# Second scan of a four-layer kernel: direction sum by an accumulating DMA, low parts by TensorE and ScalarE, softplus steps spread over more units

### Which function is being tuned?

```
xz = xf @ W_in;  xp, z = xz[..., :DIN], xz[..., DIN:]
xs = concatenate([xp, xp[:, ::-1]])              # both directions of the 8 tokens
dts, Bs, Cs = split(xs @ W_x)
delta = softplus(dts @ W_dt + 2 * b_dt)
h_t = exp(delta_t * A) * h_(t-1) + (delta_t * u_t) * B_t     # 16 states for each channel
y_t = sum over states of h_t * C_t
y = (y1 + u*D) + reversed(y2 + u*D)              # then gate, projection, group norm, residual
```

### What was edited?

The sum of the two directions, `ahead += back`, leaves GpSimd's arithmetic and becomes a DMA that GpSimd issues and that accumulates in SBUF; `ahead` and `back` get four buffers instead of two, `cs` four instead of two, and the product with C comes two steps later. The low parts of B and C were made by VectorE as bank minus high part. Now TensorE adds the negated identity times the high part into the bank, and ScalarE copies the rest out. In the softplus, log(1 + e) with its correction e - ((1 + e) - 1), the values 1 + e and (1 + e) - 1 are made by ScalarE instead of by GpSimd, the buffer `relu` is merged into `delta`, and the steps are spread over k = 1 to 7 instead of k = 1 to 6. The lags of the later stages grow. A constant `negid` (negated identity, 128 x 128) is added to the constants of this layer. The diff of the scan:

```diff
-        relu, ex, ln, grown = (m.sb("s_" + t, [P, N]) for t in ("relu", "ex", "ln", "grown"))
+        ex, one, ln = (m.sb("s_" + t, [P, N]) for t in ("ex", "one", "ln"))
+        negid = m.sb("s_negid", [P, P], F32R)
         parts_b, parts_c, parts_d, parts_u = (m.sb("s_parts" + t, [P, 2, 2, N], F32R) for t in "bcdu")
         fore, aft = m.sb("s_fore", [P, 2, NPX, TOK]), m.sb("s_aft", [P, 2, NPX, TOK])
-        ahead, back, prod = (m.sb("s_" + t, [P, 2, 2 * N]) for t in ("ahead", "back", "prod"))
-        bs, cs = m.sb("s_bs", [P, 2, 2, N]), m.sb("s_cs", [P, 2, 2, N])
+        ahead, back = (m.sb("s_" + t, [P, 4, 2 * N]) for t in ("ahead", "back"))
+        prod = m.sb("s_prod", [P, 2, 2 * N])
+        bs, cs = m.sb("s_bs", [P, 2, 2, N]), m.sb("s_cs", [P, 4, 2, N])
         ps_d, ps_u, feed = (m.banks("s_p" + t, 1, (P, 2 * N))[0] for t in ("d", "u", "feed"))
         ps_m, ps_y = (m.banks("s_p" + t, 1)[0] for t in "my")
         ready, zeroed = (m.sem("s_" + t) for t in ("ready", "zeroed"))
 
-        xp_ps, xp_done, dt_ps, b_ps, c_ps, away_done, relu_done, ex_done, ln_done, grown_done, off_done, log_done, \
-            delta_done, du_done = (m.sem("s_" + t) for t in (
-                "xpps", "xpd", "dtps", "bps", "cps", "awayd", "relud", "exd", "lnd", "grownd", "offd", "logd",
-                "deltad", "dud"))
+        xp_ps, xp_done, dt_ps, b_ps, c_ps, away_done, relu_done, ex_done, one_done, ln_done, grown_done, off_done, \
+            log_done, delta_done, du_done, b_rest, c_rest = (m.sem("s_" + t) for t in (
+                "xpps", "xpd", "dtps", "bps", "cps", "awayd", "relud", "exd", "oned", "lnd", "grownd", "offd",
+                "logd", "deltad", "dud", "brest", "crest"))
         hi_d, hi_u, hi_b, hi_c, lo_d, lo_u, lo_b, lo_c = (
             m.sem("s_" + t) for t in ("hid", "hiu", "hib", "hic", "lod", "lou", "lob", "loc"))
-        d_ps, fore_done, aft_done, u_rep, fed, ahead_done, back_done, summed, prod_done, b_rep, b_copied, c_rep, \
+        d_ps, fore_done, aft_done, u_rep, fed, ahead_done, back_done, prod_done, b_rep, b_copied, c_rep, \
             c_copied, y_part, y_done = (m.sem("s_" + t) for t in (
-                "dps", "fored", "aftd", "urep", "fed", "aheadd", "backd", "summed", "prodd", "brepd", "bcop",
+                "dps", "fored", "aftd", "urep", "fed", "aheadd", "backd", "prodd", "brepd", "bcop",
                 "crepd", "ccop", "ypart", "ydone"))
+        summed = [m.sem("s_summed" + t) for t in "01"]
         aneg, a_on_vector, a_on_scalar = prepare_a(m, "s_", c, 2)
 
-        LAG_B, LAG_D, LAG_A, LAG_P, LAG_Y, LAG_E = 6, 7, 8, 9, 10, 11
+        LAG_B, LAG_D, LAG_A, LAG_S, LAG_P, LAG_Y, LAG_E = 7, 8, 9, 10, 12, 13, 14
         block = ctx.enter_context(nc.Block())
 
         def place(u):
@@ -929,7 +933,7 @@
 
         @block.tensor
         def _(pe):
-            pe.wait_ge(ready, 4)
+            pe.wait_ge(ready, 5)
 
             def spread(bank, sel, parts):
                 for part in range(2):
@@ -948,6 +952,11 @@
                     for i in range(2):
                         mm = spread(ps_u[:, i * N:(i + 1) * N], 2 * (2 * j + i) + g, parts_u[:, half])
                     mm.then_inc(u_rep, 1)
+                if k in (3, 4) and live(s, UNITS):
+                    pe.wait_ge((hi_b, hi_c)[k - 3], gi + 8)
+                    pe.matmul(ps_m[:], negid[:], (parts_b, parts_c)[k - 3][:, par, 0], start=False, stop=True,
+                              skip_group_check=True).then_inc((b_rest, c_rest)[k - 3], 8)
+                if live(p, UNITS):
                     if v % 8 == 0:
                         pe.wait_ge(lo_d, p + 8)
                     wait(pe, fore_done, p)
@@ -1039,16 +1048,20 @@
                 rates = ps_d[:].rearrange("p (n t) -> p n t", t=TOK)
 
                 def states(i):
-                    second, buf = w % 2, w % 4 // 2
+                    second, buf = w % 2, w % (4 + 4 * (w % 2)) // 2
                     if live(q, UNITS):
                         act.wait_ge((b_rep, c_rep)[second], q - second + i + 1)
                         if second:
-                            wait(act, prod_done, q - 3)
+                            wait(act, prod_done, q - 7)
                         else:
                             wait(act, fed, q - 2)
                         act.activation((bs, cs)[second][:, buf, i], ps_m[:],
                                        ACT.Copy).then_inc((b_copied, c_copied)[second], 1)
 
+                if k in (3, 4) and live(s, UNITS):
+                    act.wait_ge((b_rest, c_rest)[k - 3], gi + 8)
+                    act.activation((parts_b, parts_c)[k - 3][:, par, 1], ps_m[:],
+                                   ACT.Copy).then_inc((lo_b, lo_c)[k - 3], 8)
                 if live(p, UNITS):
                     b, g = v % 2, place(v)[2]
                     act.wait_ge(d_ps, p + 1)
@@ -1073,24 +1086,31 @@
                     act.wait_ge(dt_ps, gi + 8)
                     wait(act, delta_done, gi)
                     act.activation(ex[:], ps_m[:], ACT.Abs, bias=bdt2[:, 0:1]).then_inc(away_done, 8)
-                    act.activation(relu[:], ps_m[:], ACT.Relu, bias=bdt2[:, 0:1]).then_inc(relu_done, 8)
+                    wait(act, du_done, gi)
+                    wait(act, hi_d, gi)
+                    wait(act, lo_d, gi)
+                    act.activation(delta[:], ps_m[:], ACT.Relu, bias=bdt2[:, 0:1]).then_inc(relu_done, 8)
                     act.wait_ge(away_done, gi + 8)
                     act.activation(ex[:], ex[:], ACT.Exp, scale=-1.0).then_inc(ex_done, 8)
-                    act.wait_ge(ex_done, gi + 8)
-                    act.activation(ln[:], ex[:], ACT.Ln, bias=1.0).then_inc(ln_done, 8)
                 if k == 2:
                     act.wait_ge(b_ps, gi + 8)
                     wait(act, b_rep, gi - 8)
                     act.activation(parts_b[:, par, 0], ps_m[:], ACT.Copy).then_inc(hi_b, 8)
+                    act.wait_ge(ex_done, gi + 8)
+                    act.activation(one[:], ex[:], ACT.Copy, bias=1.0).then_inc(one_done, 8)
                 if k == 3:
                     act.wait_ge(c_ps, gi + 8)
                     wait(act, c_rep, gi - 8)
                     act.activation(parts_c[:, par, 0], ps_m[:], ACT.Copy).then_inc(hi_c, 8)
-                if k == 4:
+                    act.wait_ge(one_done, gi + 8)
+                    act.activation(ln[:], one[:], ACT.Ln).then_inc(ln_done, 8)
+                    act.wait_ge(ln_done, gi + 8)
+                    act.activation(one[:], one[:], ACT.Copy, bias=-1.0).then_inc(grown_done, 8)
+                if k == 5:
                     act.wait_ge(delta_done, gi + 8)
                     wait(act, d_ps, gi - 8)
                     act.activation(parts_d[:, par, 0], delta[:], ACT.Copy).then_inc(hi_d, 8)
-                if k == 5:
+                if k == 6:
                     act.wait_ge(du_done, gi + 8)
                     wait(act, u_rep, gi - 8)
                     act.activation(parts_u[:, par, 0], du[:], ACT.Copy).then_inc(hi_u, 8)
@@ -1105,11 +1125,11 @@
             for h in range(HALVES):
                 dve.scalar_tensor_tensor(out=wskip[:, h], in0=c["wxp"][:, h * P:(h + 1) * P], scalar=2.0,
                                          in1=c["dskrow"], op0=ALU.mult, op1=ALU.mult).then_inc(ready, 1)
+            dve.tensor_copy(negid[:], c["negid"]).then_inc(ready, 1)
             a_on_vector(dve)
             dve.wait_ge(zeroed, 2)
 
             def body(s, u):
-                k, par, gi = u % 8, u // 8, s - u % 8
                 p, v = s - LAG_A, u - LAG_A
                 if live(p, UNITS):
                     b, buf = v % 2, v % 4 // 2
@@ -1119,25 +1139,15 @@
                     wait(dve, back_done, p)
                     dve.tensor_tensor(feed[:], ps_u[:], bs[:, buf].rearrange("p i n -> p (i n)"),
                                       ALU.mult).then_inc(fed, 1)
-                if k == 3 and live(s, UNITS):
-                    dve.wait_ge(hi_b, gi + 8)
-                    wait(dve, b_rep, gi - 8)
-                    dve.tensor_tensor(parts_b[:, par, 1], ps_m[:], parts_b[:, par, 0].bitcast(F32),
-                                      ALU.subtract).then_inc(lo_b, 8)
-                if k == 4 and live(s, UNITS):
-                    dve.wait_ge(hi_c, gi + 8)
-                    wait(dve, c_rep, gi - 8)
-                    dve.tensor_tensor(parts_c[:, par, 1], ps_m[:], parts_c[:, par, 0].bitcast(F32),
-                                      ALU.subtract).then_inc(lo_c, 8)
                 if live(p, UNITS):
                     f, a = fore[:, b].rearrange("p n t -> p (n t)"), aft[:, b].rearrange("p n t -> p (n t)")
                     dve.wait_ge(fed, p + 1)
                     dve.wait_ge(fore_done, p + 1)
-                    wait(dve, prod_done, p - 1)
-                    dve.tensor_tensor_scan(ahead[:, b], f, feed[:], 0.0, ALU.mult, ALU.add).then_inc(ahead_done, 1)
+                    wait(dve, prod_done, p - 3)
```

(54 more changed lines are left out.)

### What did one profiled run look like?

The page is one execution under the profiler, slowest core; times in us unless marked ns, Lnnn a source line. Parts: engine busy times, 40 slices in busy tenths (PEclk is TensorE's granted clock), DMA queues, the critical chain, the costliest instruction groups (busy, mean ns, idle before and its releaser), DMA issues. The chain is left out here.

```text
span 2067.3 us, 30819 instructions
## 1 busy us (share of the span) xinstructions
PE 1656.4 (80%) x9846; PEld 982.2 (48%) x9846; DVE 1602.7 (78%) x1580; ACT 1122.0 (54%) x1825; POOL 1391.9 (67%) x897
## 2 busy tenths in 40 slices
PE   5888787996777777787877777667788898888787
PEld 2555445883444444444444444325454555555323
DVE  3788655555899999999999999642699999999954
ACT  3444484344555555555555555365666666666355
POOL 1666401003999999999999999501799999999701
PEclk8999998997999999999999999888899999999888
DMA  4000000000000000000000000000000000000001
GB/s 130 2 0 0 1 0 1 1 1 0 1 1 1 0 0 0 0 0 0 0 0 0 0 0 0 18 0 1 1 1 0 0 0 0 0 0 0 1 12 41
DMA packets 5004, 11.04 MB, mean 5 GB/s; under 512 B 1744, under 2 KB 2768, under 8 KB 4688
## 3 DMA queue, kind: packets, MB, share of 16 engines
q1 hardware_dynamic: 4944, 10.29, 1.7%
HBM read 8.19 MB, written 2.10 MB: 5 GB/s over the span
## 5 line engine op out<-in xcount | busy, mean ns | idle before, releaser
L1157 POOL TENSOR_TENSOR s_ahead<-s_ahead,s_back 128x1024 f32<-128x1024 f32 x128 | 305.2, 2384 | 44.3 <-DVE s_back L1140 41.3
L1702 POOL TENSOR_TENSOR r_prod<-r_state,r_cs 128x512 f32<-128x512 f32 x256 | 323.5, 1304 | 16.3 <-DVE r_state L1643 15.9
L1194 POOL TENSOR_TENSOR s_prod<-s_ahead,s_cs 128x1024 f32<-128x1024 f32 x128 | 304.7, 2381 | 6.8 <-POOL s_ahead L1157 4.3
L1137 DVE TENSOR_TENSOR_SCAN s_ahead<-s_fore,s_pfeed 128x1024 f32<-128x1024 f32 x128 | 292.4, 2284 | 6.7 <-ACT s_fore L1056 1.6
L1140 DVE TENSOR_TENSOR_SCAN s_back<-s_aft,s_pfeed 128x1024 f32<-128x1024 f32 x128 | 289.4, 2261 | 0.0
L1056 ACT ACTIVATE s_fore<-s_pd,s_aneg 128x896 f32<-128x896 f32 x128 | 129.8, 1014 | 265.0 <-PE s_pd L936 265.0
L936 PE MATMUL s_pu<-s_partsu,selr 128*128 128x512 f32 x512 | 174.0, 464 | 100.0 <-DVE s_pfeed L1120 99.8
L1630 DVE TENSOR_TENSOR r_feed<-r_pu,r_bs 128x512 f32<-128x512 f32 x256 | 164.5, 686 | 65.0 <-PE r_pu L1472 65.0
L1595 ACT ACTIVATE r_decay<-r_pd,r_aneg 128x512 f32<-128x512 f32 x256 | 168.2, 685 | 24.4 <-PE r_pd L1472 24.1
L936 PEld LDWEIGHTS s_pu<-s_partsu,selr 128*128 128x128 f32 x512 | 94.1, 197 | 175.1 <-DVE s_pfeed L1120 124.0
L1120 DVE TENSOR_TENSOR s_pfeed<-s_pu,s_bs 128x1024 f32<-128x1024 f32 x128 | 157.8, 1233 | 18.6 <-PE s_pu L936 5.5
(11 more groups left out here) (249 smaller groups left out, 3339.7 us busy)
## 6 DMA issues: line engine op xcount, KB each, us to landing
x_act<-in_x_dram SPq DMA_DIRECT2D x8, 256.0 KB, 5.3
out_dram<-x_act SPq DMA_DIRECT2D x16, 128.0 KB, 2.3
k_scan<-in_pack_scan_dram SPq DMA_DIRECT2D x1, 1600.0 KB, 10.2
k_fir<-in_pack_fir_dram SPq DMA_DIRECT2D x1, 1600.0 KB, 13.6
k_ln<-in_pack_ln_dram SPq DMA_DIRECT2D x3, 131.0 KB, 2.7
k_mlp<-in_pack_mlp_dram SPq DMA_DIRECT2D x2, 194.0 KB, 4.8
k_l<-in_pack_l_dram SPq DMA_DIRECT2D x1, 386.0 KB, 6.7
k_attn<-in_pack_attn_dram SPq DMA_DIRECT2D x1, 358.0 KB, 6.8
```

Source lines behind the costliest of these rows:

```text
L1137: dve.tensor_tensor_scan(ahead[:, b], f, feed[:], 0.0, ALU.mult, ALU.add).then_inc(ahead_done, 1)
L1157: pool.tensor_tensor(ahead[:, b], ahead[:, b], back[:, b], ALU.add).then_inc(summed, 1)
L1194: pool.tensor_tensor(prod[:, b], ahead[:, b], cs[:, buf].rearrange("p i n -> p (i n)"), ALU.mult).then_inc(prod_done, 1)
L1702: pool.tensor_tensor(prod[:, v % 2, q], state[:, v % 2, q], cs[:, v % UNROLL // 4, q], ALU.mult).then_inc(multiplied, 1)
```

### What were the times without the change?

| what | value |
|---|---|
| median of the runs | 2071.08 us |
| the profiled execution: its time, its span | 2069.05 us, 2067.3 us |
| TensorE matmul busy | 1656.4 us (80%) |
| VectorE busy | 1602.7 us (78%) |
| GpSimd busy | 1391.9 us (67%) |
| ScalarE busy | 1122.0 us (54%) |
| stretch 1000 to 1100 us, inside the second scan | TensorE 79.19, VectorE 90.75, GpSimd 91.69, ScalarE 56.04 us busy |
| granted TensorE clock in that stretch | 0.97 of full speed |
| DMA in that stretch | no traffic |

### What did the forecast say?

The prediction took VectorE to set the pace of the second scan: 78 us removed from its path, less 20 us charged for lag, tail, gaps and late results, gave 58 us gained and 2013 us, range 2000 to 2062.

### Faster or slower?

Run time went down by 2.5%.

The changed kernel takes 2015.11 us (median of four runs, 2014.38 to 2015.84); the kernel before, run beside it, takes 2067.77 us. The ratio is 0.9745, 95% interval 0.9727 to 0.9764: 52.7 us faster.

The account below looks back on a forecast made before the run.

Parts of the forecast that it names:

- VectorE sets the pace: Second scan, steady state: VectorE's feed product and two scans cost 5.78 us a unit, against 6.41 us taken.
- 78 us on the path by the low parts and their wait: VectorE's low parts of B and C plus waiting for B's high part: 4.9 us a group, 78 us over 16.
- not the limit today: GpSimd loses 2.39 us a unit, claimed not to limit the kernel before; issuing transfers takes some back.
- the 12 us charged for small gaps: Charge against the gain for small gaps left between scans and late TensorE results around the softplus steps: 12 us.
- Fill and tail: Three more units of pipeline lag, and last units waiting for a transfer instead of an add: charged 8 us.
- Late TensorE results around the softplus steps: TensorE results arriving late near the softplus steps, charged together with small gaps between scans at 12 us.
- The way to slower: Accumulating 512 KB transfers no faster than one per 7.2 us set the pace: 101 us, 2172 us total; chance of slower 0.19.

### Why was the prediction right, and the step of it that missed?

The cause of the 52.7 us. VectorE's own work of a unit, 5.78 us, did not change; what went is what kept it from running without a break, and there were two such limits at once. One was VectorE's two low parts with its wait for the high part of B. The other was GpSimd, which in the heaviest unit of a group had 2.39 + 2.38 + 1.92 + 1.29 = 7.98 us of work, behind a wait of 1.6 us for ScalarE's exponential, and held VectorE back through two buffers. In the kernel before GpSimd was 91.7% busy, and its waits for that exponential and for the backward scan took another 6.7% (33.7 us in 500). Moving the low parts alone left the time at 2074.5 us against 2069.4: the wait for ScalarE's copy (35.5 us in 500) became a wait for GpSimd's product (41.8 us). Moving the sum to the DMA with four buffers alone gave 2052.1 us. Both together, with the steps of the softplus left at their old places, gave 2008.0 us, 61.7 us faster than before. The two parts alone add up to 12 us (17.3 gained and 5.1 lost); the other 50 come only when neither limit is left.

What of GpSimd's part was buffers and what was work: the low parts moved and four buffers, with the sum still on GpSimd, took 2030.7 us. So with the low parts moved the buffers were worth 43.8 us (2074.5 to 2030.7), and the add that left GpSimd, with the two steps of lag that the transfer brings and the product's new place ahead of the softplus steps, another 22.6 us (2030.7 to 2008.0). What the buffers are worth with the low parts still on VectorE was not measured.

Point by point:

- "VectorE sets the pace" of the scan in steady state: right in that its 5.78 us is the floor, approached to about 2% after (5.90 us a unit). It was incomplete as a statement on the kernel before, where GpSimd shared the pace.
- The step that failed was the attribution: 78 us on the path by the low parts and their wait, and GpSimd's 2.39 us an add "not the limit today". With the low parts alone moved, the kernel took 2074.5 us and no gain appeared. With the four buffers as well it took 2030.7 us, and the rest came only with the DMA. With everything changed but the sum put back on GpSimd it took 2076.4 us; that figure overstates the add, as the run with 2030.7 us also had it on GpSimd, with the softplus steps at their old places. A row of idle time said which wait ended last, not which would end next: GpSimd was right behind it.
- The floor was priced right all the same, because 6.39 us a unit before and 5.78 us of work do not depend on who causes the difference. Steady state gained 62.4 us measured; 78 less the 12 us charged for small gaps gave 66. That 2013 us came within 2 us of 2015.1 is in part luck: the forecast gain was 58 us and the measured one 52.7, and the kernel before happened to take 2067.8 us beside the changed one instead of the 2071.1 from which the forecast started.
- Fill and tail were charged with 8 us and cost 10.2 (5.7 at the first scan, 4.5 after the last).
- Late TensorE results around the softplus steps, which the 12 us were also to cover, did not show: in the changed kernel VectorE waited 1.1 us for ScalarE in 500 us and for TensorE not measurably, and with the steps at their old places no wait of VectorE shows. The kernel with these steps moved and delayed took about 7 us more than the one without (2015.1 against 2008.0; 9 us when each is taken against the kernel before measured beside it). The first scan started 3.8 us later and the scans took 2.8 us longer.
- The way to slower, an accumulating transfer that cannot be had faster than one per 7.2 us: this did not come. It landed in 4.5 us and was issued every 5.9 us, and no product but the last had to wait for one; in the group from 804 to 855 us the shortest way from an issue (824.37 us) to its product (830.76 us) was 6.4 us. GpSimd paid 0.94 us for the issue in place of 2.39 us for the add. The Trainium skill, "DMA: Bandwidth & Descriptors", section "Anatomy of one DMA — SWDGE (gpsimd) path", gives 2.0 us and 1 us for each 436 KB as a fit for a transfer issued by GpSimd; an estimate by it is 3.2 us for 524,288 bytes. The trace shows 4.5 us for this accumulating one, and the measurement decides.

### What carries over to other kernels?

In this kernel two engines were both above 90% busy, and the idle row on one of them priced the gain only because the other was freed in the same step. So count for each engine its work and its waits in the heaviest stretch of a period, not only its average, and look at how many buffers lie between the two. An engine whose load comes in bursts may need buffers for the burst: here four instead of two were worth 43.8 us once the low parts were out of the way. When a change has several parts, measure them apart and in pairs: with one of these three parts the kernel took 7 us more than without it, and the same add on GpSimd went with 2030.7 us in one arrangement and 2076.4 us in another.

### What did the hardware show beside this?

An accumulating transfer within SBUF, 512 KB in f32, landed in 4.5 us in the median of 128 (4.5 to 6.1), at a DMA share of 46 to 48%, while VectorE's scans and feed product kept their durations (2.284 to 2.287 us, 2.261 and 1.233 us unchanged). The Trainium skill, "SBUF — State Buffer", section "Who interferes with whom", states that a VectorE instruction with at most one SBUF input does not contend with GpSimd outside its 2-port performance modes. The trace agrees: the feed is in PSUM, so each scan reads one operand from SBUF, and it took the same time beside GpSimd's arithmetic and beside its issues.

GpSimd's small steps look slower after the change: the low part of delta took 1.30 us before and shows 1.88 us now. The timeline of GpSimd after shows why that is not more work (start us, duration):

```profile
828.57 1.18 POOL L1176 DMA_DIRECT2D s_ahead<-s_back  x1
829.18 1.88 POOL L1195 TENSOR_TENSOR s_partsd<-s_delta,s_partsd 128x512 fp32r<-128x512 f32 x1
830.76 2.63 POOL L1173 TENSOR_TENSOR s_prod<-s_ahead,s_cs 128x1024 f32<-128x1024 f32 x1
```

The issue runs from 828.57 to 829.75 us and the low part is recorded from 829.18 on: the records overlap by 0.57 us, and 1.88 - 0.57 = 1.31 us is the old duration. The product behind it overlaps the low part by 0.30 us, and 2.63 - 0.30 = 2.33 us is its usual duration. The busy sums in the groups of instructions count this time twice; the busy time by stretch counts it once (4.82 us busy in the 4.82 us from 828.57 to 833.39).

TensorE's clock fell to its lower level behind a long wait. In the changed kernel with the sum put back on GpSimd, TensorE stood idle 4.84 us for the low part of delta * u, and in the 4.63 us behind that the granted clock was 0.50; four spread matmuls took 2.07 us there and 1.19 us at full clock.
